# Layer-norm prologue of a two-layer graph kernel rearranged: row tiles, engines and PSUM banks reassigned

## Chip, core and metric

The kernel runs on one core of a Trainium2 chip. The metric is device time in microseconds (us) of one execution. TensorE (PE) multiplies and transposes, VectorE (DVE), ScalarE (ACT) and GpSimd (POOL) do elementwise work, SyncE (SP) issues transfers. GpSimd has no access to PSUM in this kernel; the other three do.

## What is computed

Two layers over 4096 rows of 128 features and a dense 4096 x 4096 matrix `adj`. Cut to what matters:

```python
h = jnp.maximum(_layernorm(x, axis=-1), 0.0)
# layer 0
S = (h @ W_l) @ (h @ W_r).T
beta = jax.nn.softmax(S, axis=-1)
x = x + adj @ h + gamma * (beta @ h @ W_h @ W_g)
# layer 1
h = jnp.maximum(_layernorm(x, axis=-1), 0.0)
xw = h @ weight
scale = jnp.sum(d_list * filt * d_list, axis=0)
x = x + adj @ (scale[:, None] * (adj @ xw)) + bias
```

## The kernel before

**Precision by splitting.** Every large operand is held as a high part (a copy rounded to a short format, made by ScalarE) and a low part (source minus high part, made by VectorE or GpSimd), and each product is three matmuls. So each block of data costs one ScalarE copy, one subtraction and three matmuls.

**Stages.** The rows of x are 32 tiles of 128 rows, held in `xs` (slots 8 to 11 of `slots`). In the *prologue* the tiles are loaded in three groups (tiles 0-7, 8-15, 16-31: semaphores `x_in[0..2]`), statistics are taken (`x_stats`, one bn_stats a tile; `x_moments`, six tiny linked operations for all tiles of the group), ScalarE takes the root (`x_std`), VectorE the reciprocal and bias (`x_rstd`), and the tiles are normalised in place: by ScalarE one activation a tile (`x_norm`, L687, semaphore `h_act`), or by VectorE one two-step operation a tile and a maximum over four tiles (`x_norm`, L439 and L442, `relu_ok`). TensorE transposes four tiles at a time into a PSUM bank (`h_turn`), ScalarE copies the bank (`key_high`), VectorE subtracts (`key_low`, `keyT_done`): this makes the keys, groups 0 to 7 of 512 columns. `queries(c)` makes the queries of row block c from the keys of the block by three matmuls, followed by `query_high` and `query_low` (`q_split`). `stat_high(g)` and `stat_low(g)`, the latter on GpSimd, split the normalised rows themselves, eight tiles at a time; they are the stationary operand of the later products.

**The cycles.** Then a loop of cycles n = 0, 1, ... is written out by hand on every engine. In cycle n TensorE does one unit of scores (`score_unit`, six matmuls of 512 columns, L933), one unit of probability transposes (`prob_turn`, L944, from n = 8), one of their use (`prob_use`, from n = 9), and one unit of adj (`unit`, six matmuls, L972 to L974, from n = 8). VectorE takes the scores out of PSUM (`score_move`, L495), turns a unit of adj (`turn`, L515) and makes a low part (`prob_low`); ScalarE takes exponentials (`exp_piece`, L743, from n = 1) and makes high parts (`high`, L730; `prob_high`, L734); GpSimd makes the low part of adj (`low`, L366). In the first eight cycles, the *entry*, only the scores run on TensorE, alternating between two pairs of banks, and beside them the rest of the prologue is put in by cycle number: the second half of the keys (groups 4 to 7, `h_turn` in cycles 2 to 5), two x_norm of four tiles each in cycles 0 (VectorE) and 2 (ScalarE), `stat_high` in cycles 0, 6 and 7, and `queries(1)` in cycle 6. The first eight exponentials must be ready before `prob_turn(0)`; `low(0)` must be ready before `unit(0)`, L972, the first adj unit.

**Order on queues.** Each engine runs its own instructions in the order written, so a wait holds all behind it. On GpSimd the four `stat_low` stand ahead of `low(0)`. On ScalarE `stat_high(3)` stands in cycle 7 ahead of the exponential of that cycle. SP issues x in twelve DMAs, then the first two blocks of adj, then small late tensors. `score_move(8)` overwrites the first tiles of `xs`, so before it VectorE waits for all transposes and all four `stat_low`. Between the first small products and `h_turn(0)` TensorE runs 18 transposes of the identity whose result is not used (L889).

Of the kernel before, what the change touches and what calls it, by code (L numbers as in the profile page):

```python
# [5 lines left out]
def preln_attention_graph_kernel(nc, x, adj, w_l, w_r, w_h, w_g, gamma, d_list, weight, filt, bias, out):  # L6
# [48 lines left out]
    Y_BANK = {4: 0, 5: 1, 6: 5, 7: 2, 0: 3, 1: 4, 2: 3, 3: 4}  # L55
    OUT_BANK = {0: 0, 1: 1, 2: 5, 3: 2, 4: 3, 5: 4, 6: 3, 7: 4}

    ctx = ExitStack()
    with ctx:
# [77 lines left out]
        norm_ok = sem("norm_ok"); relu_ok = sem("relu_ok"); h_act = sem("h_act"); stat_hi_ok = sem("stat_hi_ok")  # L137
# [218 lines left out]
        def _(pool):  # L356
# [30 lines left out]
            for g in range(4):  # L387
                stat_low(g)
            for n in range(-1, ONE + 16):
                for u in first_units(n + 1):  # L390
                    low(u)
# [12 lines left out]
        def _(dve):  # L404
# [31 lines left out]
            def x_norm(t0):  # L436
# [4 lines left out]
                dve.wait_ge(norm_ok, 4 if t0 < HT else 8)  # L441
                nc.vector.tensor_scalar(xs[:, t0:t0 + 4, :], xs[:, t0:t0 + 4, :], 0.0, None, ALU.max).then_inc(relu_ok, 1)  # L442

            def key_low(g):
                dve.wait_ge(key_hi_ok, g + 1)
                cols = slice(512 * g, 512 * g + 512)
                ps = one[(2, 3, 6)[g % 3]]
                nc.vector.tensor_tensor(keyT_lo[:, cols], ps, keyT_hi[:, cols].bitcast(f32), ALU.subtract)\
                  .then_inc(keyT_done, 1)
# [6 lines left out]

            dve.wait_ge(pe_setup, 1)
            nc.vector.tensor_copy(wT[:, 0:2, :], misc[0][:, 0:2 * D].rearrange("p (a d) -> p a d", a=2))\
              .then_inc(products_ok, 1)
            dve.wait_ge(x_in[0], 16 * NQ)  # L460
            x_stats(0, 8)
            x_moments(0, 8)
# [4 lines left out]
            x_rstd(0, 0, 8)  # L467
            dve.wait_ge(x_in[1], 16 * NQ)
            x_stats(8, HT)
            x_moments(8, HT)  # L470
            key_low(0)
            x_rstd(1, 8, HT)
            x_norm(HT - 4)
            key_low(1)
            dve.wait_ge(x_in[2], 16 * NQ)
            x_stats(HT, TILES)
            key_low(2)
            key_low(3)
            x_moments(HT, TILES)
            query_low(0)  # L480
            x_rstd(2, HT, TILES)


            def score_move(n):
# [6 lines left out]
                if b == 1 and v == 0:  # L491

                    dve.wait_ge(hT_raw, 8)
                    dve.wait_ge(stat_lo_ok, 4)
# [129 lines left out]
            for n in range(-TURN_AHEAD, CYCLES + 4):  # L624
# [5 lines left out]

                if n == 0:
                    x_norm(TILES - 4)
# [10 lines left out]
                if n < ONE + 17 and n >= 0:  # L643
# [20 lines left out]
                    if at == 7 and c + 2 < BLOCKS:  # L664
# [12 lines left out]
        def _(act):  # L677
# [16 lines left out]
            def key_high(g):  # L694
                act.wait_ge(hT_raw, g + 1)
                nc.scalar.activation(keyT_hi[:, 512 * g:512 * g + 512], one[(2, 3, 6)[g % 3]], ACT.Copy)\
# [10 lines left out]
            x_std(0, 8)  # L707
            act.wait_ge(rstd_ok, 1)
            x_norm(0, 8)
            act.wait_ge(xvar_ok, 2)  # L710
            x_std(8, HT)
            key_high(0)
            act.wait_ge(rstd_ok, 2)
            x_norm(8, HT - 4)
            key_high(1)
            key_high(2)
            key_high(3)
            act.wait_ge(xvar_ok, 3)
            x_std(HT, TILES)
            query_high(0)  # L720
            act.wait_ge(h_act, 8)
            stat_high(0)
            act.wait_ge(rstd_ok, 3)
            x_norm(HT, HT + 8)
# [100 lines left out]
            for n in range(-1, CYCLES + 4):  # L825
# [24 lines left out]
                if 0 <= n < ONE and at == 7 and c + 2 < BLOCKS:  # L850
# [28 lines left out]
        def _(pe):  # L879
# [7 lines left out]


            for _ in range(18):  # L889
                tr(one[0][:, 0:P], ident[:, :], ident[:, :])  # L890

            def h_turn(g):

                ps = one[(2, 3, 6)[g % 3]]
# [10 lines left out]

            for g in range(4):
                if g < 3:
                    pe.wait_ge(h_act, 4 * g + 4)
# [230 lines left out]
```

## Time and profile before

| | value |
|---|---|
| median of 3 runs | 1101.35 us (1101.22 to 1101.9) |
| the profiled execution | 1101.46 us, of which the span of instructions is 1099.7 us |
| PE busy | 1062.2 us, 97% of the span |
| DVE, ACT, POOL busy | 77%, 65%, 30% |
| TensorE's granted clock over the span | 0.99 |
| chain that ended last | PE 78%, DVE 10%, ACT 6%, issue 4% |

The profiled execution stands 0.1 us over the median. The share of busy time is an average over stages with different limits. Times in rows are microseconds from the start of the span; a duration of one instruction is in ns where it says so. Matmul records overlap, since the engine is pipelined: the distance between starts is what a matmul costs in a series, the duration of a single one is longer. A granted clock of 1.00 is 2.4 GHz, one of 0.50 is 1.2 GHz. Until the first record of the clock the view shows 1.00 for want of another value, and what the clock is then is read from durations.

### The profile page before, as it was taken

The numbers are of one execution on the slowest core, as the hardware profiler recorded it, in microseconds if no ns is written. First come the engines' busy times: TensorE is split into PE (matmuls) and PEld (weight loads), VectorE is DVE, ScalarE is ACT, GpSimd is POOL, SyncE is SP. The second block draws the span as 40 slices with busy tenths as digits, with TensorE's granted clock in tenths as the row PEclk, the third lists the DMA queues.
The fourth block names the chain that finished last, engine by engine and source line by source line (L and its number), as shares of the span: only waits on it lengthen the run. The fifth ranks groups of instructions, "written<-read, shape, count | busy, mean of one in ns | idle before, by whom it ended". The sixth has DMA issues, their size and how long they took to land.

```text
span 1099.7 us, 14578 instructions
## 1 busy us (share of the span) xinstructions
PE 1062.2 (97%) x5266; PEld 873.4 (79%) x5266; DVE 842.9 (77%) x1208; ACT 712.1 (65%) x905; POOL 331.3 (30%) x151
## 2 busy tenths in 40 slices
PE   4799999999999999999999999999999999999998
PEld 3588888888888787887888888887878888878876
DVE  5877787788777877878878787778886666588876
ACT  4755667557566666666666765857884555577774
POOL 1454444544544545444545445201000000000000
PEclk7899999999999999999999999999999999999999
DMA  9368878978978888789779779687998676699991
GB/s 206 97 184 224 217 193 213 246 192 210 249 201 214 236 209 227 215 208 235 209 204 239 219 199 325 217 357 312 414 358 314 245 273 230 240 341 391 393 360 39
DMA packets 120727, 270.93 MB, mean 246 GB/s; under 512 B 8016, under 2 KB 94800, under 8 KB 113232
## 3 DMA queue, kind: packets, MB, share of 16 engines
q1 hardware_dynamic: 115760, 267.77, 79.4%
q10 hardware_dynamic: 4896, 2.23, 0.7%
q8 instruction: 42, 0.69, 0.3%
q14 instruction: 29, 0.24, 0.1%
HBM read 195.00 MB, written 74.97 MB: 246 GB/s over the span
## 4 chain that ended last, share of the span: by engine, by line
PE 78%; DVE 10%; ACT 6%; issue 4%; ACTq 1%; POOL 0%; DMA 0%; DVEq 0%
PE bank L933 13%; PE bank L944 9%; PE bank L957 6%; PE bank L959 5%; PE bank L958 5%; PE bank L972 5%; PE bank L974 5%; PE bank L973 5%; PE bank L1039 4%; PE bank L1041 4%; PE bank L1040 4%; PE bank L1044 4%; PE bank L1046 3%; PE bank L1045 3%; DVE probT L519 2%
## 5 line engine op out<-in xcount | busy, mean ns | idle before, releaser
L366 POOL TENSOR_TENSOR asplit<-turned,asplit 128x1024 fp32r<-128x1024 f32 x128 | 306.3, 2393 | 330.3 <-ACT asplit L730 329.7
L734 ACT ACTIVATE probT<-bank 128x1024 fp32r<-128x1024 f32 x128 | 131.3, 1026 | 216.2 <-PE bank L944 216.2
L519 DVE TENSOR_TENSOR probT<-bank,probT 128x1024 fp32r<-128x1024 f32 x128 | 156.3, 1221 | 74.6 <-ACT probT L734 73.6
L933 PE MATMUL bank<-keys,qsplit 128*128 128x512 f32 x768 | 202.4, 400 | 6.3 <-DVE slots L495 4.9
L495 DVE TENSOR_SCALAR_CACHE_REDUCE slots<-bank 128x1024 f32<-128x1024 f32 x128 | 156.3, 1221 | 67.4 <-PE bank L933 65.2
L933 PEld LDWEIGHTS bank<-keys,qsplit 128*128 128x128 f32 x768 | 143.9, 191 | 37.4 <-issue 3.3
L515 DVE STREAM_TRANSPOSE turned<-adj_raw 128x1024 f32<-128x1024 f32 x128 | 159.0, 1242 | 2.1 <-DMA adjT<-turned 1.1
L730 ACT ACTIVATE asplit<-turned 128x1024 fp32r<-128x1024 f32 x128 | 134.4, 1050 | 29.4 <-PE bank L974 29.4
L743 ACT ACTIVATE slots<-slots,small 128x1024 f32<-128x1024 f32 x128 | 146.3, 1143 | 4.0 <-DVE small L502 4.0
L944 PEld LDWEIGHTS bank<-ident,slots 128*128 128x128 f32 x1024 | 120.1, 141 | 17.8 <-ACT slots L743 1.0
L944 PE MATMUL bank<-ident,slots 128*128 128x128 f32 x1024 | 133.2, 273 | 0.2 <-ACT slots L743 0.2
L972 PE MATMUL bank<-asplit,stat_hi 128*128 128x512 f32 x256 | 110.5, 432 | 1.4 <-POOL asplit L366 1.4
L957 PE MATMUL bank<-probT,stat_hi 128*128 128x512 f32 x256 | 103.9, 406 | 5.0 <-DVE probT L519 4.4
L974 PE MATMUL bank<-asplit,stat_lo 128*128 128x512 f32 x256 | 100.6, 393 | 0.0
L959 PE MATMUL bank<-probT,stat_lo 128*128 128x512 f32 x256 | 100.6, 393 | 0.0
L958 PE MATMUL bank<-probT,stat_hi 128*128 128x512 f32 x256 | 100.2, 391 | 0.0
L973 PE MATMUL bank<-asplit,stat_hi 128*128 128x512 f32 x256 | 100.0, 391 | 0.0
L603 DVE TENSOR_TENSOR asplit<-slots,asplit 128x1024 fp32r<-128x1024 f32 x65 | 78.9, 1222 | 24.4 <-ACT asplit L793 23.9
L793 ACT ACTIVATE asplit<-slots 128x1024 fp32r<-128x1024 f32 x65 | 68.4, 1058 | 18.9 <-PE bank L1046 13.2
L603 DVE TENSOR_TENSOR asplit<-adj_raw,asplit 128x1024 fp32r<-128x1024 f32 x50 | 60.9, 1222 | 20.0 <-ACT asplit L793 19.3
L957 PEld LDWEIGHTS bank<-probT,stat_hi 128*128 128x128 f32 x256 | 47.9, 187 | 27.6 <-DVE probT L519 17.7
L793 ACT ACTIVATE asplit<-adj_raw 128x1024 fp32r<-128x1024 f32 x50 | 52.6, 1056 | 15.3 <-PE bank L1046 12.8
(156 smaller groups left out, 1785.7 us busy)
## 6 DMA issues: line engine op xcount, KB each, us to landing
adj_raw<-in_adj_dram SPq DMA_DIRECT2D x128, 512.0 KB, 8.5
adjT<-turned SPq DMA_DIRECT2D x128, 512.0 KB, 5.2
slots<-adjT SPq DMA_DIRECT2D x32, 2048.0 KB, 9.7
adj_raw<-adjT SPq DMA_DIRECT2D x24, 2048.0 KB, 9.4
xw_dram<-xw_new SPq DMA_DIRECT2D x14, 256.0 KB, 8.0
xb<-in_x_dram SPq DMA_DIRECT2D x32, 64.0 KB, 6.5
x_dram<-xb SPq DMA_DIRECT2D x8, 256.0 KB, 6.6
keys<-xw_dram SPq DMA_DIRECT2D x2, 1024.0 KB, 11.4
```

What stands on the lines that cost most here:

```text
L366: nc.gpsimd.tensor_tensor(a_lo[n % 2], turned[n % NT], a_hi[n % 2].bitcast(f32), ALU.subtract)\
L495: nc.vector.tensor_scalar(slot[slot_of[b][j][i]], scores_of(n)[:, :], -1.0, None, ALU.mult, ALU.min, accum_out=pmin[:, v:v + 1]).then_inc( ...
L515: nc.vector.transpose(dst, src).then_inc(adj_turned, 1)
L519: nc.vector.tensor_tensor(pT_lo, pT_ps[:, :], pT_hi.bitcast(f32), ALU.subtract).then_inc(pT_lo_ok, 1)
L933: last = mm(sco_ps[:, 512 * f:512 * (f + 1)], a, k[:, col:col + 512], start=s, stop=e)
L944: last = tr(pT_ps[:, 512 * k + P * j:512 * k + P * (j + 1)], slot[slot_of[b][j][i]][:, col:col + P], ident[:, :])
L957: mm(pv_ps, stat_hi[:, t, :], hi, start=v == 0 and k == 0, stop=False)
L958: mm(pv_ps, stat_hi[:, t, :], lo, start=False, stop=False)
L959: last = mm(pv_ps, stat_lo[:, t, :], hi, start=False, stop=v == GB - 1 and k == 1)
L972: mm(acc_ps, stat_hi[:, t, :], hi, start=n % UNITS == 0 and k == 0, stop=False)
L973: mm(acc_ps, stat_hi[:, t, :], lo, start=False, stop=False)
L974: last = mm(acc_ps, stat_lo[:, t, :], hi, start=False, stop=n % UNITS == UNITS - 1 and k == 1)
```

## The change

Tiles 0 to 15 get one set of moments, one root and one reciprocal instead of two; ScalarE normalises tiles 0-3 and 8-11, VectorE 4-7 and 12-15. The statistics of tiles 16 to 31 are taken in pieces of 4, 10 and 2 tiles between the subtractions of the keys and the first queries. Of tiles 16 to 31 GpSimd now normalises 20-23 and 28-31 (a new `x_norm` on GpSimd with semaphores `norm_pool`, `relu_pool`) and ScalarE the rest, all ahead of cycle 1. The eight key groups get banks 2, 3, 4, 5, 2, 3, 6, 7 instead of 2, 3, 6 in turn, and the waits for earlier groups go. The identity transposes become 22 ahead of the first keys, and 12 more stand ahead of the first queries. An exponential of one element is put ahead of ScalarE's second normalisation, so that its function table is loaded there. `queries(1)` with its high and low parts moves from cycles 6 and 7 to 10 and 11; `stat_high` 0 and 1 go ahead of the cycles, 2 and 3 to cycles 7 and 8; `stat_low(3)` moves behind `low(0)`, and `score_move(8..11)` wait for one `stat_low` each. The statistics of tiles 0 to 7 move ahead of the copy of the turned weights. The core of the diff:

```diff
+    KEY_BANK = (2, 3, 4, 5, 2, 3, 6, 7)
@@ gpsimd
-            for g in range(4):
-                stat_low(g)
+            def x_norm(t0):
+
+                pool.wait_ge(rstd_ok, 2)
+                for t in range(t0, t0 + 4):
+                    nc.gpsimd.tensor_scalar(xs[:, t, :], xs[:, t, :], xmom[:, 2, t:t + 1], xmom[:, 1, t:t + 1],
+                                            ALU.subtract, ALU.mult).then_inc(norm_pool, 1)
+                pool.wait_ge(norm_pool, 4 if t0 == HT + 4 else 8)
+                nc.gpsimd.tensor_scalar(xs[:, t0:t0 + 4, :], xs[:, t0:t0 + 4, :], 0.0, None, ALU.max)\
+                  .then_inc(relu_pool, 1)
+
+            stat_low(0)
+            stat_low(1)
+            x_norm(HT + 4)
+            x_norm(HT + 12)
+            stat_low(2)
             for n in range(-1, ONE + 16):
+                if n == 8:
+                    stat_low(3)
@@ vector
+            dve.wait_ge(x_in[0], 16 * NQ)
+            x_stats(0, 8)
             dve.wait_ge(pe_setup, 1)
             nc.vector.tensor_copy(wT[:, 0:2, :], misc[0][:, 0:2 * D].rearrange("p (a d) -> p a d", a=2))\
               .then_inc(products_ok, 1)
-            dve.wait_ge(x_in[0], 16 * NQ)
-            x_stats(0, 8)
-            x_moments(0, 8)
+            dve.wait_ge(x_in[1], 16 * NQ)
+            x_stats(8, HT)
+            x_moments(0, HT)
...
-            x_rstd(0, 0, 8)
-            dve.wait_ge(x_in[1], 16 * NQ)
-            x_stats(8, HT)
-            x_moments(8, HT)
-            key_low(0)
-            x_rstd(1, 8, HT)
-            x_norm(HT - 4)
-            key_low(1)
+            x_rstd(0, 0, HT)
+            x_norm(4)
+            x_norm(12)
+
             dve.wait_ge(x_in[2], 16 * NQ)
-            x_stats(HT, TILES)
-            key_low(2)
-            key_low(3)
+            x_stats(HT, HT + 4)
+            for g in range(4):
+                key_low(g)
+            x_stats(HT + 4, HT + 14)
+            query_low(0)
+            x_stats(HT + 14, TILES)
             x_moments(HT, TILES)
-            query_low(0)
-            x_rstd(2, HT, TILES)
@@ score_move
-                if b == 1 and v == 0:
+                if b == 1 and v < 4:
 
                     dve.wait_ge(hT_raw, 8)
-                    dve.wait_ge(stat_lo_ok, 4)
+                    dve.wait_ge(stat_lo_ok, v + 1)
@@ vector, cycles
                 if n == 0:
-                    x_norm(TILES - 4)
+                    x_rstd(1, HT, TILES)
...
-                    if at == 7 and c + 2 < BLOCKS:
+                    if at == (7 if c >= 0 else 11) and c + 2 < BLOCKS:
                         query_low(c + 2)
@@ scalar
             act.wait_ge(xvar_ok, 1)
-            x_std(0, 8)
+            x_std(0, HT)
             act.wait_ge(rstd_ok, 1)
-            x_norm(0, 8)
...
+            x_norm(0, 4)
+            x_norm(8, 12)
+            for g in range(4):
+                key_high(g)
+            act.wait_ge(h_act, 4)
+            act.wait_ge(relu_ok, 1)
+            stat_high(0)
             query_high(0)
             act.wait_ge(h_act, 8)
-            stat_high(0)
-            act.wait_ge(rstd_ok, 3)
-            x_norm(HT, HT + 8)
+            act.wait_ge(relu_ok, 2)
+            stat_high(1)
+            act.wait_ge(xvar_ok, 2)
+            x_std(HT, TILES)
+
+            nc.scalar.activation(small[:, 139:140], eps_sb[:, 0:1], ACT.Exp)
+            act.wait_ge(rstd_ok, 2)
+            x_norm(HT, HT + 4)
+            x_norm(HT + 8, HT + 12)
@@ scalar, cycles
-                if n == 0:
-                    act.wait_ge(h_act, HT - 4)
-                    act.wait_ge(relu_ok, 1)
-                    stat_high(1)
-                if n == 2:
-                    x_norm(HT + 8, HT + 12)
-                if 3 <= n < 6:
+                if 3 <= n < 7:
                     key_high(n + 1)
-                if n == 6:
-                    key_high(7)
-                    act.wait_ge(h_act, HT + 4)
+                if n == 7:
+                    act.wait_ge(h_act, 12)
+                    act.wait_ge(relu_pool, 1)
                     stat_high(2)
-                if n == 7:
-                    act.wait_ge(h_act, HT + 8)
-                    act.wait_ge(relu_ok, 2)
+                if n == 8:
+                    act.wait_ge(h_act, 16)
+                    act.wait_ge(relu_pool, 2)
                     stat_high(3)
@@ tensor
-            for _ in range(18):
-                tr(one[0][:, 0:P], ident[:, :], ident[:, :])
+            def keep_busy(count):
+
+                for _ in range(count):
+                    tr(one[0][:, 0:P], ident[:, :], ident[:, :])
...
+            keep_busy(22)
             for g in range(4):
-                if g < 3:
-                    pe.wait_ge(h_act, 4 * g + 4)
+                if g % 2 == 0:
+                    pe.wait_ge(h_act, 2 * g + 4)
                 else:
-                    pe.wait_ge(relu_ok, 1)
-                    pe.wait_ge(keyT_done, 1)
+                    pe.wait_ge(relu_ok, g // 2 + 1)
                 h_turn(g)
+            keep_busy(12)
@@ tensor, cycles
                 if 2 <= n < 6:
                     g = n + 2
-                    if g < 7:
-                        pe.wait_ge(h_act, 4 * g)
+                    if g % 2 == 0:
+                        pe.wait_ge(h_act, 2 * g + 4)
                     else:
-                        pe.wait_ge(relu_ok, 2)
-                    pe.wait_ge(keyT_done, g - 2)
+                        pe.wait_ge(relu_pool, g // 2 - 1)
                     h_turn(g)
...
-                if n < ONE and at == 6 and c + 2 < BLOCKS:
-                    if c < 0:
-                        pe.wait_ge(q_split, 1)
-                    else:
+                if n < ONE and at == (6 if c >= 0 else 10) and c + 2 < BLOCKS:
+                    if c >= 0:
                         pe.wait_ge(att_ok, 2 * c + 1)
                     queries(c + 2)
```

## Rows read from the trace of the kernel before

**Rows 1.** Busy time by stretch: PE, PEld, DVE, ACT, POOL, then PEclk, DMA share, GB/s

```profile
0.00:50.00 50.00, 29.66 (x115) 22.30 (x116) 34.69 (x101) 31.57 (x60) 9.71 (x11) 0.81 0.76 154
...
60.00:100.00 40.00, 39.98 (x209) 33.10 (x208) 29.76 (x40) 24.18 (x33) 21.59 (x12) 1.00 0.83 211
```

**Rows 2.** Chain that ended last, in order of time: start, us, what

```profile
27.99 1.23 DVE slots L495 x2
...
36.94 1.13 ACT slots L743 x2
38.07 0.49 ACT keys L696
...
47.13 0.96 ACT stat_hi L692
...
48.16 2.37 POOL stat_lo L384
50.52 2.33 POOL asplit L366
...
52.90 0.50 PE bank L972
```

**Rows 3.** Issues of x on SP's queue (start, us), then KB each and us to landing

```profile
0.74 3.85 SPq L291 DMA_DIRECT2D slots<-in_x_dram  x8
4.63 2.29 SPq L305 DMA_DIRECT2D slots<-in_x_dram  x4
...
slots<-in_x_dram SPq DMA_DIRECT2D x8, 128.0 KB, 3.6
slots<-in_x_dram SPq DMA_DIRECT2D x4, 256.0 KB, 5.9
```

**Rows 4.** Timeline of VectorE: start, us, what [idle before and its releaser]

```profile
6.05 1.63 DVE L424 BATCH_NORM_STATS2 uT<-slots 128x6 f32<-128x128 f32 x8
...
14.59 1.11 DVE L439 TENSOR_SCALAR slots<-slots,uT 128x128 f32<-128x128 f32 x4
15.74 0.43 DVE L442 TENSOR_SCALAR slots<-slots 128x512 f32<-128x512 f32 x1
...
20.58 1.27 DVE L448 TENSOR_TENSOR keys<-bank,keys 128x512 fp32r<-128x512 f32 x2
21.77 0.17 DVE L414 TENSOR_TENSOR uT<-uT 128x16 f32<-128x16 f32 x1
...
29.14 3.18 DVE L439 TENSOR_SCALAR slots<-slots,uT 128x128 f32<-128x128 f32 x4
```

**Rows 5.** Transposes of L890 in two stretches: duration ns min/median/max, first and last start

```profile
L890 PE MATMUL bank<-ident x5: 421/421/421, 7.0 to 7.8; 128*128 128x128 f32 x5
L890 PE MATMUL bank<-ident x3: 273/273/361, 10.0 to 10.3; 128*128 128x128 f32 x3
```

**Rows 6.** A short stretch in which TensorE's clock falls: busy time, then PEclk

```profile
47.60:47.80 0.20, 0.20 (x2) 0.73 0.08 20
```

**Rows 7.** Timeline of TensorE: score units at the low and at the full clock

```profile
25.03 7.00 PE L933 MATMUL bank<-keys,qsplit 128*128 128x512 f32 x18 [1.41 <-DVE qsplit L454]
...
54.41 1.55 PE L933 MATMUL bank<-keys,qsplit 128*128 128x512 f32 x6
```

**Rows 8.** Timeline of ScalarE

```profile
25.38 3.19 ACT L687 ACTIVATE slots<-slots,uT 128x128 f32<-128x128 f32 x8 [0.18 <-DVE uT L434]
...
29.53 1.28 ACT L743 ACT_TABLE_LOAD   x1
```

**Rows 9.** One line's instructions over the span: duration ns min/median/max, starts, form

```profile
L524 DVE TENSOR_TENSOR small<-small x8: 157/744/1335, 99.6 to 711.7; 128x4 f32<-128x4 f32 x8
L399 POOL TENSOR_TENSOR hn<-hn x1: 453/453/453, 69.4 to 69.4; 32x128 f32<-32x128 f32 x1
```

**Rows 10.** Timeline of GpSimd

```profile
1.21 0.29 POOL L360 TENSOR_SCALAR_AFFINE_SELECT ident<-ident 128x128 f32<-128x128 f32 x1 [0.24 <-POOL ident L358]
29.59 2.39 POOL L384 TENSOR_TENSOR stat_lo<-slots,stat_hi 128x1024 fp32r<-128x1024 f32 x1 [1.93 <-ACT stat_hi L692]
```

More of the change, by code:

```diff
@@ L136, in preln_attention_graph_kernel @@
         stats_ok = sem("stats_ok"); xvar_ok = sem("xvar_ok"); xstd_ok = sem("xstd_ok"); rstd_ok = sem("rstd_ok")
-        norm_ok = sem("norm_ok"); relu_ok = sem("relu_ok"); h_act = sem("h_act"); stat_hi_ok = sem("stat_hi_ok")
+        norm_ok = sem("norm_ok"); relu_ok = sem("relu_ok"); norm_pool = sem("norm_pool"); relu_pool = sem("relu_pool"); h_act = sem("h_act"); stat_hi_ok = sem("stat_hi_ok")
         stat_lo_ok = sem("stat_lo_ok"); pe_setup = sem("pe_setup"); products_ok = sem("products_ok")
@@ L440, in x_norm @@
                                             ALU.subtract, ALU.mult).then_inc(norm_ok, 1)
-                dve.wait_ge(norm_ok, 4 if t0 < HT else 8)
+                dve.wait_ge(norm_ok, 4 if t0 == 4 else 8)
                 nc.vector.tensor_scalar(xs[:, t0:t0 + 4, :], xs[:, t0:t0 + 4, :], 0.0, None, ALU.max).then_inc(relu_ok, 1)
@@ L446, in key_low @@
                 cols = slice(512 * g, 512 * g + 512)
-                ps = one[(2, 3, 6)[g % 3]]
+                ps = one[KEY_BANK[g]]
                 nc.vector.tensor_tensor(keyT_lo[:, cols], ps, keyT_hi[:, cols].bitcast(f32), ALU.subtract)\
@@ L695, in key_high @@
                 act.wait_ge(hT_raw, g + 1)
-                nc.scalar.activation(keyT_hi[:, 512 * g:512 * g + 512], one[(2, 3, 6)[g % 3]], ACT.Copy)\
+                nc.scalar.activation(keyT_hi[:, 512 * g:512 * g + 512], one[KEY_BANK[g]], ACT.Copy)\
                   .then_inc(key_hi_ok, 1)
@@ L706, in _ @@
             act.wait_ge(xvar_ok, 1)
-            x_std(0, 8)
+            x_std(0, HT)
             act.wait_ge(rstd_ok, 1)
-            x_norm(0, 8)
[L710 to L719, printed above, removed]
+            x_norm(0, 4)
[5 more added lines that the diff above has]
+            stat_high(0)
             query_high(0)
             act.wait_ge(h_act, 8)
-            stat_high(0)
-            act.wait_ge(rstd_ok, 3)
-            x_norm(HT, HT + 8)
+            act.wait_ge(relu_ok, 2)
[6 more added lines that the diff above has]
+            x_norm(HT + 8, HT + 12)
             def high(n):
@@ L832, in _ @@
                     high(u)
-                if n == 0:
-                    act.wait_ge(h_act, HT - 4)
-                    act.wait_ge(relu_ok, 1)
-                    stat_high(1)
-                if n == 2:
-                    x_norm(HT + 8, HT + 12)
-                if 3 <= n < 6:
+                if 3 <= n < 7:
                     key_high(n + 1)
-                if n == 6:
-                    key_high(7)
-                    act.wait_ge(h_act, HT + 4)
+                if n == 7:
+                    act.wait_ge(h_act, 12)
+                    act.wait_ge(relu_pool, 1)
                     stat_high(2)
-                if n == 7:
-                    act.wait_ge(h_act, HT + 8)
-                    act.wait_ge(relu_ok, 2)
+                if n == 8:
+                    act.wait_ge(h_act, 16)
+                    act.wait_ge(relu_pool, 2)
                     stat_high(3)
                 c, at = n // 16 - 1, n % 16
-                if 0 <= n < ONE and at == 7 and c + 2 < BLOCKS:
+                if 0 <= n < ONE and at == (7 if c >= 0 else 11) and c + 2 < BLOCKS:
                     query_high(c + 2)
@@ L886, in _ @@
             mm(misc[1][:, 0:D], wT[:, 0, :], wT[:, 1, :], start=True, stop=True).then_inc(pe_setup, 1)
-            for _ in range(18):
-                tr(one[0][:, 0:P], ident[:, :], ident[:, :])
+            def keep_busy(count):
+                for _ in range(count):
+                    tr(one[0][:, 0:P], ident[:, :], ident[:, :])
             def h_turn(g):
-                ps = one[(2, 3, 6)[g % 3]]
+                ps = one[KEY_BANK[g]]
                 for b in range(4):
```

## Prediction, made before the changed kernel ran

> **What bounds the kernel now.** I read the busy time by stretch first. From 60 us on TensorE is busy 39.98 of 40 us [rows 1]: whatever brings TensorE to its continuous work earlier by t takes t from the whole, and whatever adds a matmul behind that point adds its time. In the first 50 us TensorE is busy 29.66 us, at a mean clock of 0.81 [rows 1]. So what can be won by rearranging lies in the 20.3 us of idle time there, in the few behind it, and in the slow clock. The second view is the chain of waits in order of time: it says what sets the moment of the first adj unit, 52.90 us, the point from which TensorE runs without gaps. Read backwards: unit(0) waits for GpSimd's low(0) (50.52), that stands behind the last stat_low (48.16), that behind ScalarE's stat_high(3) (47.13, where its wait began to count; it starts 0.1 earlier), and before it exponentials alternate with key copies (36.94, 38.07) back to the first score_move at 27.99 [rows 2]. So I follow two marks: **M1**, the start of score_move(0), 27.99, and **M2**, the start of unit(0), 52.90. The third view is the timeline of each engine, for prices.
>
> **Up to M1.** Of x, eight pieces are issued in 3.85 us and land after 3.6 us in the middle, so the fourth (tiles 0-7) is there near 5.8, the eighth near 8.1; the last four (tiles 16-31) land near 13 [rows 3]. New order on VectorE: statistics of 8 tiles, 1.63 us [rows 4]: 5.8 to 7.4. The copy of the turned weights, 0.4, which ran first and now stands behind them, ends at 7.8, 1.7 us later than it did; behind it TensorE waits for it with its product and the 22 transposes. Statistics of tiles 8-15 from 8.1 to 9.8. Six linked moments cost 1.2 us (six by the 0.2 between starts), the two splits of the product, reciprocal and bias 0.85: rstd_ok at 11.9. Now the two engines run side by side: ScalarE 8 tiles in 3.19 [rows 8], to 15.1; VectorE twice 1.58 (1.11 and 0.43 with their gap [rows 4]), to 15.0. Transposes of identity: in the low clock one each 0.21, so 22 take 4.7, from about 8.5 to 13.2, and h_turn(0) is due at 13.6: no cost. Keys 0 to 3 are copied by ScalarE from 15.1 with 0.49 each [rows 2]; VectorE puts four tile statistics in front (0.8, to 15.9) and subtracts four times 0.6 (1.27 for two with the last one's tail [rows 4]), to 18.4. The bank waits go: in their place stands VectorE's own order. The 12 transposes (1.3 us at full clock, 2.6 at half) start at 16.1 and are over before 18.7. queries(0), high part, ten statistics in between (2.0, to 20.4) and low part let score_unit(0) start at 21.1, against 25.03 before [rows 7].
>
> The next step is not in the trace of before as such. x_moments of tiles 16-31 is due at 21.5, but stat_high(0) and (1) are now issued ahead of it, so that GpSimd runs stat_low(1) from 20.7 to 23.1 (2.39 [rows 10]). In the trace four tile normalisations on VectorE took 1.11 us alone and 3.18 while such a subtraction ran on GpSimd [rows 4, 10], and a two-input operation of 4 elements took 157 ns at best and up to 1335 ns over the span [rows 9]: these wait for GpSimd's instruction to end. I take the moments, which begin with two SBUF inputs, as held until 23.1, which makes 1.6 us, and ending at 24.35. Bounds: 0 if VectorE gets in between, 2.4 if it comes just too late. The Trainium skill, SBUF — State Buffer, section SBUF: two separate sides, has it as a lock: whichever of VectorE (two SBUF inputs, or a two-port mode) and GpSimd starts first holds the shared port pair for the whole instruction. The trace agrees (3.18 against 1.11).
>
> The score unit itself is ready earlier or as late: from 21.1, at the low clock 2.9 us (three units took 7.00, the last part of it faster [rows 7]), 24.0; at the full clock 1.4 less. So **M1 comes at 24.4**, 3.6 us earlier, and the clock hardly touches it.
>
> **From M1 to M2.** It took 24.9 us. VectorE: score_move(0) 1.2, then reciprocal and bias 0.45 instead of the blocked 3.18 + 0.43 of x_norm [rows 4]: rstd_ok at 26.1. ScalarE's table load (1.28 [rows 8]), which lay in a wait, lies in this one too, between 24.7 and 26.2. ScalarE then normalises eight tiles, 3.19 [rows 8], to 29.4, and four of them are no longer between exponentials; the first exponential starts at 29.4, the next at 30.5 instead of 36.94 [rows 2]. Then by the chain's prices (exponential 1.13, key copy 0.49 [rows 2]) cycles 1 to 6 take until 38.7 on ScalarE; the wait for the maximum of score_move(5) costs 0.6 of it. VectorE, with 1.14 a score_move, 0.19 for the small reduction of each second, 0.6 a key and 1.16 the turn of adj, comes out level with it: turn(0) ends at 38.9. high(0) 0.95, then stat_high(2) from 39.85; before, the same place was held by stat_high(3) at 47.0, behind high(0). From there the tail is the same three steps: GpSimd 2.37, GpSimd 2.33, matmul, 5.85 us from the start of stat_high [rows 2]. **M2 comes at 45.7**, 7.2 us earlier. stat_low(3) stood ahead of low(0) and now stands behind it; low(1), queued behind it, ends at 50.35, and unit(1) is due one cycle behind unit(0), at 50.75, so it just fits. stat_high(3), in cycle 8 instead of 7, delays prob_high(0) to 44.9, needed with its low part by 48.6.
>
> **GpSimd's normalisation** has no row. It holds the transposes of keys 5 and 7, behind which the score units of cycles 4 and 6 are queued, and stat_low(2) and low(0) stand behind it on GpSimd. Bounds for one tile: 0.29 (one input, 128x128) [rows 10] and 0.453 (two inputs, 128 elements) [rows 9]; for the maximum of four tiles 0.6 to 1.3, the latter half of a subtraction of 1024 elements with what it starts with. I take the one-input row for the tile and 1.0 for the maximum: 2.2 a block, 3.1 at most. Two blocks from 26.1 end at 30.5 to 32.3. Key 7's transposes are due at 33.5 and may start as late as 34.45 before score_move(6) at 36.5 waits: a block may cost 4.2 before it costs anything. I price it at nothing.
>
> **What goes into TensorE's full part.** queries(1) lay in cycle 6, where TensorE waits anyway. In cycle 10 its three matmuls of 512 columns stand in continuous work: a score unit, six of these, takes 1.38 between starts at full clock [rows 7], so 0.7 us. Bounds 0 and 0.8. Its copies on ScalarE and VectorE have idle time in cycle 11.
>
> **TensorE's clock.** The identity transposes began at 421 ns each and were at 273 ns by 10.0 us [rows 5], with only these on the engine: they raise the clock. It fell at 47.7 behind a wait of 3 us for score_move(7) [rows 6]. With 22 transposes to 13.2, then four h_turn and 12 more, I expect it full from about 13.5 to 20, low again for the first score units. A wait of 2 to 4 us ahead of score_unit(8) will lower it once more, as before; the unit and prob_turn(0) then run slower into idle time. If it stays low beyond 45.7, unit(0) and what follows cost up to 1.5 more.
>
> The Trainium skill, TensorE: Matmul & The Clock Gate, Part 4: PE-mode transpose, says the full clock does not engage for transpose mode, which isn't counted as activity like matmuls. The rows show the rise behind transposes, so the sum goes by the rows.
>
> **Sum.** 1101.46 - 7.2 + 0.7 = 1094.9 for the profiled execution, of which 1.8 lie around the span; the median stands 0.1 below it, which leaves 1094.9 as it is within the tenths of this sum.
>
> **Rivals.**
> A, *identity transposes don't keep the clock*: h_turn and the 12 transposes at half clock, 2.6 us from 16.9, so queries(0) start at 19.5 instead of 18.4 and take 0.8 longer. stat_high(1) and stat_low(1) move behind, M1 at 26.4. 1096.9. Against it stand rows 5. This is what the page's rule would make of it. 0.07.
> B, *only the start moves*: something else holds cycles 1 to 7 (the reductions, the chain between VectorE and ScalarE), and M1 to M2 takes 24.9 as before: 1101.46 - 3.6 + 0.7 = 1098.6. Against it: three pieces of that chain go, 3.1 on VectorE, 1.6 and 0.9 on ScalarE. 0.06.
> C, *no lock at the moments*, score unit at the full clock: M1 at 22.7, the rest 1.7 earlier: 1093.2; with queries(1) in a gap 1092.5. For it: a shift of 0.8 us on either engine decides. 0.10.
> D, *GpSimd too slow*: each us that a block costs over 4.2 delays key 7 and all behind it by 2. At 1.0 a tile (5.3 a block) 1097.1; at 1.4 (6.9) the change is worth 1.1 us, no difference: 1100.3. 0.06.
> E, **slower**: the same place, beyond 7.4 us a block or 1.5 a tile; at 2.5 a tile (11.3 a block) key 7 comes 14 us late: 1109.1. Against it: that is eight times the one-input row. What speaks for it is only that no row shows an operation with two scalars for each partition on this engine. 0.03.
> The forecast, 1094.9 with about 1 us to each side: 0.68.
>
> **Range and chances.** From 1092.5 (C) to 1098.5, which takes in A, D at 1.0 a tile, and 1.5 for the clock on top of it; most of B and of D's dearer part and E are left out. About 0.2% (2.2 us) is what a measurement can tell from no change: faster 0.91 (forecast, A, B just, C), same 0.06, slower 0.03.
>
> **What would show it.** First score_move near 24.4, with the first moment of tiles 16-31 lasting over 1 us beside GpSimd's subtraction; the first exponential near 29.4; GpSimd's tile at 0.3 to 0.45; unit(0) at 45.7; TensorE full from there, with three more matmuls in cycle 10. I am wrong if TensorE has gaps after unit(0), if GpSimd's block is over 4.2, or if cycles 1 to 7 are not level between ScalarE and VectorE.

## The result, and the profile after

The changed kernel takes 1097.53 us, median of 6 runs (1095.77 to 1098.71), against 1101.69 (1101.22 to 1102.64) before on the same chips: ratio 0.9964, 95% interval 0.9952 to 0.9976. The forecast was 1094.9 in a range of 1092.5 to 1098.5. The sign and the range held; of the 6.5 us forecast, 4.2 came.

The profiled execution took 1098.51 us, its span is 1096.7. Its view of busy time by stretch answers to [rows 1]:

```profile
0.00:50.00 50.00, 32.41 (x143) 25.45 (x144) 36.63 (x96) 30.52 (x54) 22.80 (x23) 0.90 0.79 168
50.00:60.00 10.00, 10.00 (x53) 8.42 (x53) 6.74 (x9) 5.76 (x7) 7.02 (x4) 1.00 0.53 131
```

TensorE is now full from 50 us on; the mean clock of the first 50 us rose from 0.81 to 0.90, and GpSimd has 13 us more to do there. The timeline of VectorE has the first mark (L430 to L435 are now the moments, L510 score_move):

```profile
20.95 2.22 DVE L430 TENSOR_TENSOR uT<-uT 128x16 f32<-128x16 f32 x1
23.20 0.19 DVE L431 TENSOR_TENSOR uT<-uT 128x16 f32<-128x16 f32 x1
...
24.15 1.22 DVE L510 TENSOR_SCALAR_CACHE_REDUCE slots<-bank 128x1024 f32<-128x1024 f32 x1
```

The step to see is 20.95: a sum of two tiles of 128x16, the same form that took 0.17 before [rows 4], lasts 2.22 us and ends at 23.17, when GpSimd's stat_low(1) does (20.73 and 2.40 in the next view). The timeline of GpSimd (L385 stat_low, L392 and L395 the two steps of its x_norm, L367 low):

```profile
20.73 2.40 POOL L385 TENSOR_TENSOR stat_lo<-slots,stat_hi 128x1024 fp32r<-128x1024 f32 x1 [0.42 <-ACT stat_hi L706]
25.86 3.14 POOL L392 TENSOR_SCALAR slots<-slots,uT 128x128 f32<-128x128 f32 x4 [2.73 <-DVE uT L450]
29.08 1.50 POOL L395 TENSOR_SCALAR slots<-slots 128x512 f32<-128x512 f32 x1
30.56 3.14 POOL L392 TENSOR_SCALAR slots<-slots,uT 128x128 f32<-128x128 f32 x4
33.80 1.50 POOL L395 TENSOR_SCALAR slots<-slots 128x512 f32<-128x512 f32 x1
```

A tile costs 0.785 (3.14 / 4), the maximum 1.50, a block 4.7 from start to start (30.56 - 25.86). The chain of waits shows who waits for it, and answers to [rows 2]:

```profile
33.80 1.51 POOL slots L395
...
35.34 0.65 PE bank L907 x4
36.00 1.40 PE bank L945 x6
...
37.42 1.23 DVE slots L510 x2
38.65 1.17 DVE turned L530
...
40.81 1.05 ACT stat_hi L706
...
41.93 2.40 POOL stat_lo L385
44.33 2.32 POOL asplit L367
...
46.70 0.79 PE bank L984
```

From GpSimd's second block the chain runs through key 7's transposes, score_unit(6), its score_move, turn(0), ScalarE and GpSimd to unit(0) at 46.70. Last, TensorE's timeline from there (L984 to L986 the adj unit, L913 the first matmul of queries(1)):

```profile
46.70 0.79 PE L984 MATMUL bank<-asplit,stat_hi 128*128 128x512 f32 x1 [1.47 <-POOL asplit L367]
47.29 0.63 PE L985 MATMUL bank<-asplit,stat_hi 128*128 128x512 f32 x1
47.72 0.63 PE L986 MATMUL bank<-asplit,stat_lo 128*128 128x512 f32 x1
...
49.42 1.70 PE L945 MATMUL bank<-keys,qsplit 128*128 128x512 f32 x6
...
53.12 0.47 PE L984 MATMUL bank<-asplit,stat_hi 128*128 128x512 f32 x1
...
59.58 0.39 PE L913 MATMUL bank<-keys,g_hi 128*128 128x512 f32 x1
```

From the second on, the matmuls of unit(0) stand 0.43 apart instead of 0.23: it runs at 1.2 GHz. From unit(0) to unit(1) it takes 6.42 us (53.12 - 46.70); before, 5.05 (57.95 - 52.90). The view by stretches, of TensorE alone, shows the clock's fall before unit(0) and its rise in it (length, TensorE's busy time, its granted clock, DMA share, GB/s):

```profile
42.00:43.00 1.00, 1.00 (x6) 0.96 0.00 0
43.00:44.00 1.00, 1.00 (x6) 0.50 0.28 115
...
49.00:50.00 1.00, 1.00 (x4) 0.63 0.00 0
```

**Where the time went.** Four marks suffice: M1, score_move(0); M2, unit(0); the distance from unit(0) to unit(1); and M3, score_move(11), the first behind queries(1), beyond which the program is the same in all kernels here.

| kernel | M1 | M2 | unit(0) to (1) | M3 |
|---|---|---|---|---|
| before | 27.99 | 52.90 | 5.05 | 65.99 |
| changed | 24.15 | 46.70 | 6.42 | 61.82 |

6.20 gained at M2, 1.37 given back at the low clock, 0.66 for queries(1): 4.17 at M3. The medians differ by 4.16; that the two agree so closely is luck, since the interval of the ratio stands for 2.6 to 5.3 us. From M3 to the last score_move it takes 633.87 before and 633.88 after. Only the second layer (last score_move to the last activation) is 1.2 us longer in this profile, 395.38 against 394.14, which is why the two spans differ by 3.0 only; a second profile of the kernel before, below, has 395.57 there.

### The profile page after: what moved, and what is told of

It is laid out like the page before. It is cut to its first block, busy times and chain, and to the rows that moved or that the text cites. A ratio compares the mean times of both kernels' runs of the same rounds, so it can differ in the third digit from the quotient of the medians.

```text
span 1096.7 us, 14604 instructions
## 1 busy us (share of the span) xinstructions
PE 1062.1 (97%) x5282; PEld 874.2 (80%) x5282; DVE 841.8 (77%) x1200; ACT 708.7 (65%) x897; POOL 340.5 (31%) x161
## 4 chain that ended last, share of the span: by engine, by line
PE 78%; DVE 10%; ACT 5%; issue 4%; POOL 1%; ACTq 1%; DMA 0%; SPq 0%; DVEq 0%
PE bank L945 13%; PE bank L956 9%; PE bank L969 6%; PE bank L971 5%; PE bank L970 5%; PE bank L984 5%; PE bank L986 5%; PE bank L985 5%; PE bank L1051 4%; PE bank L1056 4%; PE bank L1053 4%; PE bank L1052 4%; PE bank L1058 4%; PE bank L1057 4%; DVE probT L534 2%
## 5 line engine op out<-in xcount | busy, mean ns | idle before, releaser
L367 POOL TENSOR_TENSOR asplit<-turned,asplit 128x1024 fp32r<-128x1024 f32 x128 | 306.4, 2394 | 330.0 <-ACT asplit L746 329.3
L510 DVE TENSOR_SCALAR_CACHE_REDUCE slots<-bank 128x1024 f32<-128x1024 f32 x128 | 156.3, 1221 | 68.9 <-PE bank L945 68.1
L984 PE MATMUL bank<-asplit,stat_hi 128*128 128x512 f32 x256 | 111.0, 434 | 1.5 <-POOL asplit L367 1.5
L986 PE MATMUL bank<-asplit,stat_lo 128*128 128x512 f32 x256 | 101.1, 395 | 0.0
```

What stands on the lines that cost most here:

```text
L367: nc.gpsimd.tensor_tensor(a_lo[n % 2], turned[n % NT], a_hi[n % 2].bitcast(f32), ALU.subtract)\
L510: nc.vector.tensor_scalar(slot[slot_of[b][j][i]], scores_of(n)[:, :], -1.0, None, ALU.mult, ALU.min, accum_out=pmin[:, v:v + 1]).then_inc( ...
L984: mm(acc_ps, stat_hi[:, t, :], hi, start=n % UNITS == 0 and k == 0, stop=False)
L986: last = mm(acc_ps, stat_lo[:, t, :], hi, start=False, stop=n % UNITS == UNITS - 1 and k == 1)
```

## The experiments

Twelve runs follow; three of them profile a kernel a second time. Since the same program's time varies by 2 to 5 us from one execution and chip to the next, the conclusions rest on the marks, and the ratios to the kernel before stand beside them. The changed kernel's own two profiles differ by 0.27 at M1, 0.25 at M2 and 0.52 at M3, so a difference of that size says nothing.

| run | M1 | M2 | unit(0) to (1) | M3 | ratio, 95% interval |
|---|---|---|---|---|---|
| changed kernel again | 24.42 | 46.95 | 6.64 | 62.34 | 0.9958 (0.9945 to 0.9971) |
| stat_low(1) behind x_norm | 22.19 | 44.71 | 5.05 | 58.46 | 0.9939 (0.9922 to 0.9957) |
| maximum cut short | 24.21 | 45.83 | 5.55 | 60.11 | 0.9944 (0.9927 to 0.9961) |
| waits filled | 24.31 | 46.87 | 5.02 | 60.59 | 0.9946 (0.9930 to 0.9963) |
| queries(1) in cycle 8 | 24.46 | 46.99 | 5.04 | 60.06 | 0.9946 (0.9927 to 0.9965) |
| no identity transposes | 25.46 | 47.97 | 5.00 | 61.67 | 0.9950 (0.9931 to 0.9969) |
| no GpSimd x_norm | 23.96 | 48.74 | 5.01 | 62.44 | 0.9973 (0.9962 to 0.9984) |
| three edits together | 22.07 | 44.64 | 5.01 | 57.67 | 0.9928 (0.9916 to 0.9940) |
| and tiles split | 22.31 | 45.09 | 5.02 | 58.12 | 0.9935 (0.9923 to 0.9948) |
| before, stat_low(3) later | 27.59 | 50.95 | 6.77 | 65.74 | 0.9966 (0.9952 to 0.9979) |
| the same again | 27.75 | 51.12 | 6.85 | 66.00 | 0.9977 (0.9966 to 0.9988) |
| before again | 27.91 | 52.83 | 5.03 | 65.92 | 1.0006 (0.9994 to 1.0018) |

**1. stat_low(1) behind GpSimd's normalisation.**

```diff
             stat_low(0)
-            stat_low(1)
             x_norm(HT + 4)
             x_norm(HT + 12)
+            stat_low(1)
```

> Changed kernel with GpSimd's stat_low(1) moved behind its two normalisation blocks. Theory (the missing part of the gain went to GpSimd's normalisation, 4.7 us a block, which holds key 7, and to unit(0) at the low clock; the first moment of tiles 16-31 is held by stat_low(1)): the first moment takes 0.2 us instead of 2.22, score_move(0) starts at 22.2 to 23.4 instead of 24.15, GpSimd's second block ends 1.5 to 2 us earlier than 35.3, unit(0) starts near 45.1 instead of 46.70, the time falls by 1.6. Rival (the moment is long for another reason than stat_low(1)): it stays at 2.2 and nothing moves. Rival (ScalarE's and VectorE's chain of cycles 1 to 7 binds, not GpSimd): it moves too, as the start moves, so this run tells only of the first rival.

VectorE's timeline of this run:

```profile
20.87 0.19 DVE L430 TENSOR_TENSOR uT<-uT 128x16 f32<-128x16 f32 x1
...
22.19 1.23 DVE L510 TENSOR_SCALAR_CACHE_REDUCE slots<-bank 128x1024 f32<-128x1024 f32 x1
```

The moment takes 0.19. So it was stat_low(1) that held it; M1 and M2 both move by 2.0. Nothing else in the program changed, so the hold is shown. M3 moved by 3.4, the 1.4 beyond this because in this execution the low clock ended at 43.13, before unit(0). Whether the edit or chance did that, no run shows.

**2. GpSimd's maximum cut short.** It runs over 2 columns of each tile; the ReLU of tiles 20-23 and 28-31 is left out but for these.

```diff
-                nc.gpsimd.tensor_scalar(xs[:, t0:t0 + 4, :], xs[:, t0:t0 + 4, :], 0.0, None, ALU.max)\
+                nc.gpsimd.tensor_scalar(xs[:, t0:t0 + 4, 0:2], xs[:, t0:t0 + 4, 0:2], 0.0, None, ALU.max)\
```

> Changed kernel in which GpSimd's maximum runs over 2 of the 128 columns of its tiles, which leaves the ReLU out of the rest of tiles 20-23 and 28-31. Theory (GpSimd's blocks of 4.7 us hold key 7 and cycle 6): a block takes 3.4, the second ends near 32.7 instead of 35.3, TensorE no longer waits for it before key 7, unit(0) comes 0.7 to 1.0 earlier, the time falls by as much. Rival (the level chain of ScalarE and VectorE binds, GpSimd is only named): unit(0) within 0.2 of 46.70, the time unchanged.

GpSimd's timeline, and under it TensorE's:

```profile
29.35 3.14 POOL L392 TENSOR_SCALAR slots<-slots,uT 128x128 f32<-128x128 f32 x4
32.57 0.24 POOL L395 TENSOR_SCALAR slots<-slots 128x8 f32<-128x8 f32 x1
```

```profile
32.81 1.64 PE L945 MATMUL bank<-keys,qsplit 128*128 128x512 f32 x6
34.29 0.60 PE L907 MATMUL bank<-ident,slots 128*128 128x128 f32 x4
```

The second block ends at 32.8 and key 7's transposes follow the score unit without a wait. unit(0) comes 0.87 earlier than the 46.70 of the first profile and 1.12 earlier than the 46.95 of the second. GpSimd did bind, by about that much: of the 2.5 us that its blocks got shorter only 0.9 to 1.1 count, the rest runs into the next bound. The rival, within 0.2, is out. The timed runs are too coarse for it (0.9944 against 0.9964 and 0.9958, with overlapping intervals).

**3. TensorE's waits filled** (`fill` is a row of identity transposes into bank 6).

```diff
+                if n == 8:
+                    pe.wait_ge(keyT_done, 7)
+                    fill(28)
                 if n < ONE:
                     score_unit(n)
...
+                if n == 8:
+                    fill(13)
                 for u in first_units(n):
                     unit(u)
```

> Changed kernel with 28 identity transposes into an idle bank ahead of score_unit(8) and 13 ahead of unit(0), where TensorE waits. Theory (the waits lower the clock, so unit(0) and the start of the next unit run at 1.2 GHz, 1.4 us): the clock stays at 1.00, unit(0) to unit(1) takes 5.05 us instead of 6.42, unit(0) itself starts where it did (46.7) or 0.2 earlier, the time falls by 1.4. Rival (identity transposes don't keep the clock): the granted clock falls all the same, distance 6.4, no gain.

```profile
38.74 3.22 PE L906 MATMUL bank<-ident 128*128 128x128 f32 x28
41.83 1.61 PE L950 MATMUL bank<-keys,qsplit 128*128 128x512 f32 x6
43.28 1.04 PE L961 MATMUL bank<-ident,slots 128*128 128x128 f32 x8
44.16 1.58 PE L906 MATMUL bank<-ident 128*128 128x128 f32 x13
46.87 0.50 PE L989 MATMUL bank<-asplit,stat_hi 128*128 128x512 f32 x1 [1.13 <-POOL asplit L367]
47.21 0.40 PE L990 MATMUL bank<-asplit,stat_hi 128*128 128x512 f32 x1
47.45 0.39 PE L991 MATMUL bank<-asplit,stat_lo 128*128 128x512 f32 x1
```

unit(0) starts where it did, 46.87, and its matmuls stand 0.23 apart from the second on; the distance to unit(1) is 5.02. So the 1.4 us were the clock. That the transposes keep it up rests on more than this one profile: the three profiles with filled waits (this one, and the two of kernels built on it below) show no low clock behind 30.04 us until the last microseconds of the span, while in each of the eleven without fill a low stretch begins between 39.7 and 48.3. Over the whole execution the granted clock was 0.998 to 0.999 in the four of this kernel, and 0.994 to 0.997 in the eleven of the changed one. In the timed runs the gain of 1.4 us that was expected doesn't show (1097.51 against 1097.53, on different chips).

**4. queries(1) in cycle 8.**

```diff
+                if n == 8:
+                    pe.wait_ge(keyT_done, 8)
+                    queries(1)
                 for u in first_units(n):
                     unit(u)
...
-                if n < ONE and at == (6 if c >= 0 else 10) and c + 2 < BLOCKS:
-                    if c >= 0:
-                        pe.wait_ge(att_ok, 2 * c + 1)
+                if n < ONE and at == 6 and 0 <= c and c + 2 < BLOCKS:
+                    pe.wait_ge(att_ok, 2 * c + 1)
                     queries(c + 2)
```

`query_high(1)` and `query_low(1)` go to cycle 9 with it.

> Changed kernel with queries(1) in cycle 8, between prob_turn(0) and unit(0), where TensorE waits 1.47 us, and its high and low parts in cycle 9. Theory (in cycle 10 they add 0.68 us to continuous work): unit(0) starts where it did, the distance of cycles 10 to 11 falls by 0.7, the time falls by 0.7. Rival (three matmuls at the low clock take 1.3 and delay unit(0), or the copies get in the way of cycle 9): a gain under 0.3.

```profile
46.28 0.49 PE L915 MATMUL bank<-keys,g_lo 128*128 128x512 f32 x1
46.99 0.50 PE L984 MATMUL bank<-asplit,stat_hi 128*128 128x512 f32 x1 [0.22 <-POOL asplit L367]
```

From unit(1), 52.03, to M3 it takes 8.03 us, against 8.70 in the changed kernel: 0.67 for the three matmuls. They fill most of the wait ahead of unit(0) (0.22 is left of 1.47). The low clock lasted from 43.08 to 46.49 here, unit(0) ran at the full clock, and M3 moved by 1.76 in all. That the three matmuls brought the clock back in time isn't shown: in experiments 1, 5 and 9 it was up before unit(0) without them.

**5. Without the identity transposes at the start.**

```diff
-            keep_busy(22)
...
-            keep_busy(12)
```

> Changed kernel without its 22 and 12 identity transposes at the start. Theory (they hold the clock up for the first keys and queries): the clock is low until the first score units, queries(0) take 0.8 us more and the second pair of key transposes 0.5 to 0.9 more, stat_high(1) and with it stat_low(1) and the moments move by 1, unit(0) comes 1 us later, the time rises by about 1. Rival (the held moments hide the clock altogether): no difference, within 0.3.

```profile
13.61 3.67 PE L907 MATMUL bank<-ident,slots 128*128 128x128 f32 x16 [5.14 <-ACT slots L701]
18.79 0.77 PE L913 MATMUL bank<-keys,g_hi 128*128 128x512 f32 x1 [1.50 <-DVE keys L464]
```

queries(0) start at 18.79 instead of 18.14 and at half the clock (the first record of a full clock is at 25.9, against 12.2 in the changed kernel); M1 comes 1.31 later and M2 1.27 later. The transposes are worth what the theory said, at M2. At M3 nothing of it is left (61.67 against 61.82), since here the low stretch was over before unit(0).

**6. One part alone in the kernel before**, stat_low(3) behind low(0).

```diff
-            for g in range(4):
+            for g in range(3):
                 stat_low(g)
             for n in range(-1, ONE + 16):
+                if n == 8:
+                    stat_low(3)
```

`score_move(8)` to (11) wait for one stat_low each, as in the change.

> Kernel before with one part of the change alone: stat_low(3) behind low(0) on GpSimd, and score_move(8) to (11) waiting for one stat_low each. Theory: low(0) starts at 47.5 instead of 50.52; unit(0) then waits for prob_turn(0), which ends at 51.5, and starts at 51.5 instead of 52.90; the time falls by 1.4. Rival (the clock's low stretch now reaches into unit(0), or low(1) comes too late): a gain of 0.5 or less.

```profile
50.95 0.78 PE L974 MATMUL bank<-asplit,stat_hi 128*128 128x512 f32 x1
51.53 0.63 PE L975 MATMUL bank<-asplit,stat_hi 128*128 128x512 f32 x1
```

In the trace the rival holds: unit(0) comes 1.95 earlier, runs at half the clock, and 1.7 of the gain is gone at M3. The timed runs don't agree with that: a gain of 0.34%, more than the two microseconds at M2. Its profile was of its slowest execution, 1102.69 against a median of 1100.06. So it and the kernel before were profiled again:

> The kernel before with stat_low(3) behind low(0), once more beside the kernel before itself: its first profile was of its slowest execution (1102.69 against a median of 1100.06) and gave only 0.25 us at score_move(11). Theory (the gain at unit(0), 2 us, is kept when the low clock does not reach into it): unit(0) near 51.0, unit(1) 5.05 to 6.8 later, time 1.5 to 2.5 under the kernel before. Rival (the clock always takes it back): under 0.7.

> The kernel before itself, profiled once more. Its executions on the chips of the later runs lie between 1101 and 1106 us, the first profile stood at 1101.46. Theory (where the low clock falls differs from one execution to the next, and the first profile was a lucky one): score_move(0) at 28.0 and unit(0) at 52.9 again within 0.5, but from unit(0) to unit(1), or in the first score units, 0.5 to 1.5 us more; score_move(11) at 66 to 67.5. Rival (the entry is the same in every execution, the spread comes from the second layer): score_move(11) at 66.0 within 0.2, and the time from score_move(127) to the last activation beyond the 394.14 of the first profile.

The second profile of the edited kernel shows the same (unit(0) 51.12, then 6.85), again in one of its slower executions, 1102.33 with a median of 1100.62; the timed gain is 0.23%, 2.5 us. The kernel before shows the same entry as in its first profile within 0.1 us, so the theory that the first was a lucky one is out; only the second layer is 1.4 longer, as its rival had it. The part alone is worth 1.7 to 1.95 us at unit(0) and 2.5 us (1.3 to 3.7) in time. How the two fit is open: it would fit if most timed executions had no low clock in unit(0), which no profile of this kernel shows. Their mean clocks don't settle it: in the second series executions at 0.989, the profiled one's value, took from 1099.78 to 1102.33.

**7. The changed kernel again, and three edits together** (1, 4, and the fill with 26 transposes ahead of score_unit(8) and 13 behind queries(1)).

> The changed kernel itself, once more, beside the next three. Theory (whether unit(0) runs at the low clock hangs on when TensorE's waits fall, not on the program's text alone): score_move(0) and unit(0) at 24.2 and 46.7 again within 0.3; from unit(0) to unit(1) either 5.05 or up to 6.5 us; time 3.5 to 5.5 under before. Rival (the low clock there is fixed by the program): 6.4 again.

M1 and M2 repeat within 0.3 us, 6.64 follows. But the low stretch lies elsewhere:

```profile
46.95 0.50 PE L984 MATMUL bank<-asplit,stat_hi 128*128 128x512 f32 x1 [2.52 <-POOL asplit L367]
...
47.53 0.44 PE L986 MATMUL bank<-asplit,stat_lo 128*128 128x512 f32 x1
47.77 0.63 PE L984 MATMUL bank<-asplit,stat_hi 128*128 128x512 f32 x1
```

In the first profile the clock fell at 42.92, at the end of score_unit(8), and prob_turn(0) and unit(0) ran slow; here both that score unit and prob_turn(0) ran at the full clock, TensorE waited 2.52 us, and the clock fell at 47.75, after unit(0) had begun. The loss is alike, its place is not.

> Changed kernel with three edits together: stat_low(1) behind GpSimd's normalisation, queries(1) in cycle 8 ahead of unit(0) with its copies in cycle 9, and identity transposes in TensorE's waits of cycle 8 (26 and 13). Theory (the three gains lie in different places): unit(0) at 44.7, unit(1) 5.05 later, score_move(11) at 57.8 or earlier instead of 61.8, time 3.5 to 4 under the changed kernel and 7.5 to 8 under before. Rival (they overlap, the low clock was the cause of the others' gain as well): only 2 under the changed kernel.

```profile
31.70 1.50 POOL slots L395
...
33.25 0.66 PE bank L912 x4
...
42.24 2.36 POOL asplit L367
...
44.64 0.50 PE bank L989
```

The three gains add up (2.0 for the hold, 1.4 for the clock, 0.7 for queries(1)): M3 is 57.67, 4.2 under the changed kernel's first profile and 4.7 under its second. On one chip the medians are 1094.93 against 1098.39 for the changed kernel, 3.5 us, with spreads of 1.6 and 1.5 us; against the kernel before the ratio is 0.9928. This version is the fastest here. Its chain still starts at GpSimd's blocks.

**8. Tiles split**: as before, and ScalarE takes two of the four tiles of each block.

```diff
-            x_norm(HT, HT + 4)
-            x_norm(HT + 8, HT + 12)
+            x_norm(HT, HT + 6)
+            x_norm(HT + 8, HT + 14)
```

GpSimd's x_norm covers tiles 22, 23 and 30, 31, and the waits are set to match.

> As the run of the three edits together, and ScalarE takes two of the four tiles of each GpSimd block (20, 21, 28, 29), so GpSimd's block is 2.3 us and ScalarE has 1.6 more ahead of its first exponential. Theory (GpSimd's blocks hold keys 5 and 7): the transposes of key 7 start 2 us earlier or more, the waits of ScalarE for the maxima go, unit(0) comes 0.3 to 0.6 earlier than with the three edits alone. Rival (ScalarE is the bound of cycles 1 to 7): unit(0) comes 1 to 1.6 later.

```profile
24.11 4.63 ACT slots L701 x12
28.74 2.27 ACT slots L759 x4
31.00 0.49 ACT keys L710
...
45.09 0.50 PE bank L989
```

GpSimd's blocks are gone from the chain, and ScalarE's twelve activations stand there instead. unit(0) comes 0.45 later: neither expectation in size. Of this 0.25 stand already at M1, ahead of all that the edit touches, and from M1 to M2 it is 0.2, no more than two profiles of one program differ by. The rival names the next bound rightly, and the two bounds lie within half a microsecond of each other.

**9. Without GpSimd's normalisation**: ScalarE normalises all of tiles 16 to 31.

```diff
-            x_norm(HT + 4)
-            x_norm(HT + 12)
             stat_low(2)
...
-            x_norm(HT, HT + 4)
-            x_norm(HT + 8, HT + 12)
+            x_norm(HT, TILES)
```

> Changed kernel without GpSimd's normalisation: ScalarE normalises tiles 16 to 31, 3.2 us more ahead of its first exponential. Theory (GpSimd's part is worth something, less than its tiles, since its blocks hold keys 5 and 7): first exponential at 32.2, unit(0) 1 us later than 46.7, time 1 us longer. Rival (GpSimd binds so hard that its part is worth nothing): unit(0) and time the same within 0.3.

```profile
25.90 6.17 ACT slots L699 x16
32.07 2.27 ACT slots L756 x4
```

The first exponential is at 32.07, as expected, unit(0) at 48.74, 1.8 to 2.0 later, where 1 had been expected. At M3 the difference to the changed kernel is 0.1 to 0.6, because here the clock was up at unit(0) (the low stretch ended at 47.25); in the timed runs 1.2 us (1099.58 against 1098.39, one chip). GpSimd's quarter of the tiles is worth about 2 us at unit(0).

## Why the prediction was right or wrong

**Up to M1: right.** 24.4 forecast, 24.15 measured. The statistics, moments, normalisation and keys came at their prices from [rows 4] and [rows 8]. The held moment was priced at 1.6 us and cost 2.0 (2.22 less 0.19), because it came up earlier, at 20.95 instead of 21.5. Its end is set by stat_low(1), and that was forecast for 23.1 and measured at 23.17. Experiment 1 shows the cause. The first score units were expected at the low clock; in the first profile it came only at 25.85, in the second at 20.44, and M1 differs by 0.27 between them, so the clock hardly touches it, as forecast. The Trainium skill, SBUF — State Buffer, section SBUF: two separate sides, has this as an exclusive lock held for the whole instruction, and the trace agrees: 2.22 us beside stat_low(1), 0.19 without it.

**From M1 to M2: the chain right, one term at nothing that wasn't.** 21.3 forecast, 22.55 measured. The first exponential started at 29.07, for which 29.4 was forecast, and with GpSimd's maximum cut short (experiment 2) M1 to M2 took 21.62, so the level chain of VectorE and ScalarE was priced right to 0.3. The step that failed is GpSimd's normalisation, "I price it at nothing". I took 2.2 us a block and 3.1 at most, from a one-input row of 0.29 and a two-input row of 0.453; the tile cost 0.785 and the block 4.7. The maximum, bounded at 1.3, cost 1.50. Rival D had the rule right (over 4.2 a block every microsecond costs two: 2 x 0.5 = 1.0), and its point, named beforehand as a sign of being wrong, was passed by half a microsecond; experiment 2 measured 0.87 to 1.12. The bound from above was the mistake: a form that no row shows was bounded by rows of simpler forms. Its two scalars for each partition, named in rival E as the only thing that no row shows, were left out of the upper end; and the rows taken were too cheap even without them, since with a constant instead, 128 columns would take about 0.55 us (an estimate from experiment 2: 0.24 for 8 columns, 1.50 for 512).

**Behind M2: a cost in the range, not in the sum.** The forecast expected a low clock ahead of unit(0) and "up to 1.5 more" if it lasted. In the first profile it lasted until 49.75 and cost 1.37; in the second it began only after unit(0) had, which the forecast did not have, and cost 1.6. That it would be over in time was assumed from the kernel before, where the waits and unit(0) lay so that the clock rose at 51.1, 1.8 us ahead of it. Moving unit(0) by some microseconds against the rise was itself the reason to put it in the sum. Experiment 3 shows the cause and its size. Both profiles of the changed kernel paid it; the edited kernels of experiments 1, 4, 5 and 9 had the low stretch over before unit(0). Whether that comes of their edits or of chance is open.

**queries(1): right.** 0.7 forecast, 0.66 to 0.68 measured (experiment 4).

**Identity transposes: right, and rival A wrong.** The clock was up from 12.2 on behind 22 of them, and without them M2 came 1.27 later (2.0 in rival A's sum). The Trainium skill, TensorE: Matmul & The Clock Gate, Part 4: PE-mode transpose, says that the full clock doesn't engage for transpose mode. Here the clock stayed up through 28 transposes in a row in experiment 3, with nothing else on the engine for 3.1 us, and the measurement decides. The transposes of this kernel are fp32.

**Rivals B and C.** B is out: M1 to M2 took 22.55, not 24.9. C, no lock, did not happen in the change; experiment 1 is C made on purpose, and M1 came at 22.19, where C had 22.7.

**The sum**: 0.25 better at M1, 1.25 worse to M2, 1.37 for the clock: 2.4 of the 2.6 us by which the median lies over the forecast. The other 0.2 is as much as the kernel before took more in six executions, 1101.69, than the 1101.46 from which the forecast was counted.

## What to carry to other kernels

Bound the price of an instruction that the trace doesn't have by its nearest form and then ask what it has in addition; where its engine holds the next stage, put the price at which it starts to cost beside it, and if bound and point lie within a factor of two, count it. When a start-up is shortened, look at TensorE's waits just ahead of the continuous part: what used to recover the clock in idle time may now do so in paid time, and a few useless transposes in the waits keep it up. Whether work that has to be done anyway serves as well is not shown here. Beside a long GpSimd instruction even a tiny two-input operation of VectorE can be a dear one (2.22 us for 0.19), and moving the GpSimd instruction was the single edit that gained most at unit(0), 2.0 us.

## What the runs showed of the hardware that was not expected

A GpSimd tensor_scalar of 128x128 with two per-partition scalars takes 0.785 us, of 128x512 with a constant 1.50, of 128x8 0.24 to 0.25: with one input it costs 2.5 ns a column ((1.50 - 0.25) / 504), no less than the two-input subtraction, 2.40 us for 1024 or 2.3 ns each.

The place of the low stretch of TensorE's clock differs between executions of one program: it ended at 49.75 in the one profile of the changed kernel and at 51.16 in the other, after beginning at 42.92 and at 47.75. With the waits filled none came there. That this is what spreads the changed kernel's times over 3 us is not shown. The second layer, in which no kernel here differs, took between 394.14 and 395.72 us in the fourteen profiles.
